# Two mixture-of-experts FFN stages of a macaron block rewritten, on eight cores: gather of tokens, biases, order of the expert layers, load order

## Chip, cores and metric

One Trainium2 chip, one program on all 8 of its cores. The metric is device microseconds of the slowest core, median of several executions.

## What is computed

A macaron block on x of shape (4, 1024, 128): x += 0.5 FFN(LN(x)); x += Attention(LN(x)); x += 0.5 FFN(LN(x)). The FFN lets experts choose tokens:

```python
grouped = x.reshape(b, s // g, g, d)                     # g = 32 tokens per group
logits = jnp.einsum('bntd,des->bntes', grouped, Wc) + bc # 32 experts x 4 sets
logits = logits + tie
perm = (logits == jnp.max(logits, axis=-3, keepdims=True)).astype(x.dtype)
permuted = jnp.einsum('bntd,bntes->bnesd', grouped, perm)
inner = jax.nn.relu(jnp.einsum('bnesd,esdf->bnesf', permuted, W1) + b1)
result_permuted = jnp.einsum('bnesf,esdf->bnesd', inner, W2) + b2
result = jnp.einsum('bnesd,bntes->bntd', result_permuted, perm)
```

Attention: 16 heads of 64, two null keys per head, l2-normed q and k, ALiBi, causal. All is fp32.

## The kernel before

Each core holds one batch element's 1024 tokens and owns 512 of them. `build` loads the inputs (`load`, all on SP's queue), then runs `ffn` on all 8 tiles of 128 tokens (block f1), `attention`, `ffn` on the 4 own tiles (block f2), and the store. Blocks are separated: the next begins when all engines have ended the one before. Between engines there are hand-written semaphores; each engine's order is the program text's.

`ffn`, per half q (`PARTS` = 2, `SIZE` tiles each): VectorE makes the normalised tokens z (`tile_stats`, `rsqrt`, L335); TensorE runs products that keep its clock up (`keep_clock`, L82) and transposes z (L201); ScalarE copies zT (L303); TensorE makes the logits (L208); VectorE adds bias and tie (L345), takes the group maximum (L349) and compares (`permT`, L353); TensorE turns permT back (L214). For the gather, z is split into a high (`zh`, ScalarE L301) and a low part (`zl`, GpSimd L187), rounded fp32r, and the chosen columns are placed by `place` (L283, both engines) into the block-diagonal `taken`, zeroed beforehand (L298), so that one tile takes two 512-column matmuls (L223, L224). `keep_tokens` (L292) copies the tokens to G.

The first layer is 128 small matmuls for (expert, set) with 32 weight columns each (L248), in four blocks of 8 experts, all ahead of the second layer, 32 matmuls (L237). Between them VectorE adds b1 (L371) and ScalarE does four Relu of 32 rows (L316) into hb. In f2 the moving columns are doubled (`TWICE`), from 64 to 128 in the second layer. VectorE adds b2 while it writes R (L364). Then R is transposed tile by tile (L269), copied to Rt by ScalarE and VectorE in turn (L322, L376), given back to the tokens (`give`, L258) and added to x (L380).

In f1, `opening` puts other work in: constants on GpSimd, the null keys' norm on VectorE behind z (`square_null_keys`, which waits for all nine small loads), and behind f1's Relus `split_high` on ScalarE: key_scale and the high part `wh` of the attention's projection weights `w_all` (L1165); GpSimd subtracts for the low part `wl` (L1139), behind the null keys' chain (`null_bias` from `null_dist`, `newton_rsqrt`). fp32 matmuls appear as two records each, fp32r ones and transposes as one.

## Time and profile before

| | us |
|---|---|
| median of 3 runs | 284.13 (284.04 to 284.23) |
| profiled execution | 283.86 |
| span of its slowest core, core 3 | 282.1 |
| spans of the 8 cores | 274.9 to 282.1 |
| TensorE busy / weight loads / VectorE / ScalarE / GpSimd | 241.8 / 212.2 / 197.3 / 160.9 / 103.5 |

All rows are of core 3. Times run from the start of its span. A row's "idle before" is what the engine waited ahead of it, with the releaser; "issue" means that it waited for nothing that the profile shows. The first FFN runs from 0 to 57.2 us, the attention from 57.5, the second FFN from 245.0.

### The profile page before, as it was taken

The numbers are of one execution on the slowest core, as the hardware profiler recorded it, in microseconds if no ns is written. First come the engines' busy times: TensorE is split into PE (matmuls) and PEld (weight loads), VectorE is DVE, ScalarE is ACT, GpSimd is POOL, SyncE is SP. The second block draws the span as 40 slices with busy tenths as digits, with TensorE's granted clock in tenths as the row PEclk, the third lists the DMA queues.
The fourth block names the chain that finished last, engine by engine and source line by source line (L and its number), as shares of the span: only waits on it lengthen the run. The fifth ranks groups of instructions, "written<-read, shape, count | busy, mean of one in ns | idle before, by whom it ended". The sixth has DMA issues, their size and how long they took to land. (4 is left out here: it accounts for less than half of the span.)

```text
span 282.1 us, 7285 instructions; the slowest of 8 cores (274.9 to 282.1 us)
## 1 busy us (share of the span) xinstructions
PE 241.8 (86%) x2727; PEld 212.2 (75%) x2727; DVE 197.3 (70%) x540; ACT 160.9 (57%) x398; POOL 103.5 (37%) x267
## 2 busy tenths in 40 slices
PE   6487378978757999999999999999999978597794
PEld 6355378677745888988988989889889877386682
DVE  2758138478768868989899799798997781537253
ACT  7116292304262895958959959679588572223601
POOL 6141617311073644647537446365370000210000
PEclk9869859979975899999999999999999999569799
DMA  4799800000000000000000000000000000000001
GB/s 94 190 304 297 297 6 0 2 1 0 2 1 0 0 2 2 1 2 5 0 2 2 0 5 0 2 3 0 2 3 0 2 0 2 0 3 0 6 0 41
DMA packets 4100, 9.05 MB, mean 32 GB/s; under 512 B 1504, under 2 KB 3296, under 8 KB 3680
## 3 DMA queue, kind: packets, MB, share of 16 engines
q1 hardware_dynamic: 4064, 8.58, 10.3%
q8 instruction: 22, 0.36, 0.5%
q14 instruction: 14, 0.11, 0.1%
HBM read 8.31 MB, written 0.26 MB: 30 GB/s over the span
## 5 line engine op out<-in xcount | busy, mean ns | idle before, releaser
L830 ACT ACTIVATE a_prob<-a_prob,a_neg_max 128x1024 f32<-128x1024 f32 (+3 forms) x64 | 52.7, 826 | 28.1 <-DVE a_neg_max L923 28.1
L923 DVE CUSTOM_DVE_ANT_0 a_prob<-a_ring,dist,a_null_min 128x512 f32<-128x512 f32 (+1 forms) x64 | 44.6, 735 | 6.7 <-PE a_ring L706 6.7
L714 PE MATMUL a_ring<-ident,a_prob 128*128 128x128 f32 x320 | 41.1, 276 | 1.6 <-DVE a_probT L909 1.6
L714 PEld LDWEIGHTS a_ring<-ident,a_prob 128*128 128x128 f32 x320 | 35.7, 142 | 5.5 <-issue 3.2
L732 PEld LDWEIGHTS a_outT<-a_probT,a_v 128*64 128x64 f32 x640 | 34.8, 137 | 2.6 <-issue 2.6
L732 PE MATMUL a_outT<-a_probT,a_v 128*64 128x128 f32 x640 | 36.7, 274 | 0.0
L621 POOL TENSOR_TENSOR a_square<-a_vectors 128x512 f32<-128x512 f32 x22 | 22.9, 1040 | 28.9 <-ACT a_vectors L851 26.8
L823 ACT COPY a_probT<-a_ring 128x512 f32<-128x512 f32 (+1 forms) x56 | 26.3, 563 | 8.0 <-PE a_ring L714 8.0
L760 PE MATMUL a_ring<-wh,a_xh 128*128 128x256 f32 (+2 forms) x72 | 25.2, 349 | 1.0 <-DVE a_xl L1004 1.0
L909 DVE COPY a_probT<-a_ring 128x512 f32<-128x512 f32 (+1 forms) x40 | 21.7, 577 | 5.8 <-PE a_ring L714 5.8
L597 POOL TENSOR_TENSOR a_unit<-a_vectors,a_rnorm 128x512 f32<-128x512 f32 x22 | 22.4, 1044 | 8.4 <-DVEq L976 6.9
L702 PE MATMUL a_ring<-a_kh,a_qh 64*128 64x512 f32 (+1 forms) x96 | 21.2, 435 | 3.4 <-DVE a_kl L987 1.8
L82 PEld LDWEIGHTS f_ps<-ident 128*128 128x128 f32 x116 | 17.9, 245 | 6.0 <-issue 3.6
L762 PE MATMUL a_ring<-wh,a_xl 128*128 128x256 f32 (+2 forms) x72 | 22.0, 305 | 0.0
L761 PE MATMUL a_ring<-wl,a_xh 128*128 128x256 f32 (+2 forms) x72 | 21.9, 305 | 0.0
L923 DVE CUSTOM_DVE_ANT_0 a_prob<-a_ring,dist,a_half_min 128x512 f32<-128x512 f32 (+1 forms) x32 | 20.4, 675 | 1.1 <-PE a_ring L706 1.1
L942 DVE SCALAR_TENSOR_TENSOR x<-a_ring,a_rtotal,x 128x128 f32<-128x128 f32 x64 | 17.9, 343 | 4.5 <-PE a_ring L741 4.4
L82 PE MATMUL f_ps<-ident 128*128 128x128 f32 x116 | 18.1, 329 | 3.4 <-POOL ident L1114 2.3
L237 PE MATMUL f_ps<-f_hb,w 128*128 128x128 f32 x128 | 18.6, 318 | 0.0
L704 PE MATMUL a_ring<-a_kl,a_qh 64*128 64x512 f32 (+1 forms) x96 | 18.3, 375 | 0.0
L237 PEld LDWEIGHTS f_ps<-f_hb,w 128*128 128x128 f32 x128 | 18.2, 232 | 0.1
L706 PE MATMUL a_ring<-a_kh,a_ql 64*128 64x512 f32 (+1 forms) x96 | 18.2, 374 | 0.0
(171 smaller groups left out, 482.6 us busy)
## 6 DMA issues: line engine op xcount, KB each, us to landing
w<-in_W SPq DMA_DIRECT2D x2, 2048.0 KB, 13.2
w_all<-in_w_qkv SPq DMA_DIRECT2D x1, 1728.0 KB, 22.9
x<-in_x SPq DMA_DIRECT2D x1, 512.0 KB, 5.1
wo<-in_w_out SPq DMA_DIRECT2D x1, 512.0 KB, 18.7
dist<-in_dist SPq DMA_DIRECT2D x1, 512.0 KB, 22.4
wqT<-in_w_qT SPq DMA_DIRECT2D x1, 512.0 KB, 24.3
out_x<-x SPq DMA_DIRECT2D x1, 256.0 KB, 2.4
wc<-in_Wc SPq DMA_DIRECT2D x1, 64.0 KB, 4.1
```

Of the source, the lines that this page charges most:

```text
L82: nc.tensor.matmul(out, ident[:, :], ident[:, :], start=True, stop=True)
L237: ins = nc.tensor.matmul(r_bank(j)[:, P * k:P * k + P], w2[:, e, :], h, start=True, stop=True)
L597: ops.tensor_tensor(unit[:, g, :, :, :], vectors[:, g, :, :, :], rnorm[:, g, :, :].unsqueeze(3).to_broadcast([P, 4, 2, DH]), ALU.mult).the ...
L621: nc.gpsimd.tensor_tensor(square[:, g, :, :, :], part, part, ALU.mult).then_inc(squared[g], 1)
L714: ins = nc.tensor.transpose(bank[:, P * (j % 4):P * (j % 4) + P], prob[t][:, h, P * j:P * j + P], ident[:, :])
L732: ins = nc.tensor.matmul(outT[own[h], P * t:P * t + P], v[r][:, j, own[h]], probT[t][:, h, P * j:P * j + P], start=(j == 0), stop=(j == ke ...
L760: nc.tensor.matmul(out, xh[:, c], high, start=True, stop=False)
L761: nc.tensor.matmul(out, xh[:, c], low, start=False, stop=False)
L762: ins = nc.tensor.matmul(out, xl[:, c], high, start=False, stop=True)
L823: nc.scalar.copy(probT[t][:, h, c:e], bank[:, 0:e - c]).then_inc(freed[k], 1)
L830: nc.scalar.activation(p, p, ACT.Exp, bias=neg_max[a][:, t, h:h + 1], scale=-1.0, accum_out=row_sum[a][:, t, h:h + 1]).then_inc(exp_done[t ...
L923: nc.vector.tensor_tensor_reduce(out=prob[t][:, h, first:end], in0=bank[:, 0:end - first], in1=dist[:, N - wide(t) + first:N - wide(t) + e ...
```

## The change

- Gather: no split, no `taken`. permT is turned back and copied once (`perm`, ScalarE), and each group of 32 tokens is gathered by an fp32 matmul over its own 32 rows, four groups into four PSUM banks. `keep_tokens` copies by bank.
- Biases: b1 by a matmul against columns of the identity that opens each first-layer bank, b2 by a matmul with permT that opens the output banks. b1 and b2 are laid out transposed for it.
- Relu straight from PSUM, two of the four 32-row parts on ScalarE, two on VectorE. R is copied by both in turn.
- Order: logits of half 0 ahead of the transposes of half 1; first and second layer interleaved by blocks of 8 experts; six tiles of R transposed ahead of the first give-back. In f2 the doubled columns go, 8 experts share a bank.
- Loads: the nine small ones go to ScalarE's queue, `w_all` ahead of the expert weights, b1 and b2 ahead of W1 and W2 with a semaphore of their own. `wh` is made in thirds between the copies of zT, then key_scale; `wl` in thirds, ahead of the null keys' chain. In f1 ScalarE so waits for `w_all` behind its first zT copy.

The core of the diff:

```diff
-    OUTER = 4
+    OUTER = 4 * P // (NS * NG)
-    TWICE = max(1, P // (NS * NG))
+    TURNED = 6
+    G_BANKS = ((4, 5, 6, 7), (0, 1, 2, 3))
+    H_BANKS = (4, 5, 6, 0)
+    R_BANKS = (1, 2, 4)
+    Y_BANKS = (7, 3)
+    TURN_BANKS = (5, 6, 0, 1, 2, 4)
...
             for q in range(PARTS):
                 pe.wait_ge(z_ready, q + 1)
...
+                    ins = nc.tensor.transpose(ps[Z_BANKS[q]][:, P * t:P * t + P], z[:, SIZE * q + t, :], ident[:, :])
                 ins.then_inc(zT_full, 1)
+                if loaded and q == 0:
+                    pe.wait_ge(loaded[0], 2 * 16)
+                pe.wait_ge(zT_ready, q + 1)
+                nc.tensor.matmul(ps[LOGIT_BANKS[q]][:, 0:SIZE * P], wc[:, :], zT[:, columns(q)], start=True, stop=True).then_inc(logits, 1)
+            keep_clock(nc, ident, ps[7][:, 0:P], 6)
             for q in range(PARTS):
-                pe.wait_ge(zT_ready, q + 1)
-                nc.tensor.matmul(ps[BANKS[q][0][1]][:, 0:SIZE * P], wc[:, :], zT[:, columns(q)], start=True, stop=True).then_inc(logits, 1)
-            keep_clock(nc, ident, ps[7][:, 0:P], 8)
+                pe.wait_ge(permT_ready, q + 1)
+                for t in range(SIZE):
+                    ins = nc.tensor.transpose(ps[PERM_BANKS[q]][:, P * t:P * t + P], permT[:, SIZE * q + t, :], ident[:, :])
+                ins.then_inc(perm_full, 1)
+            def gather(q):
                 pe.wait_ge(perm_ready, q + 1)
                 for t in range(SIZE):
-                    out = ps[BANKS[q][1][t]]
-                    nc.tensor.matmul(out[:, :], zh[:, SIZE * q + t, :], taken[q][:, t, :, :], start=True, stop=False)
-                    nc.tensor.matmul(out[:, :], zl[:, SIZE * q + t, :], taken[q][:, t, :, :], start=False, stop=True).then_inc(g_full, 1)
+                    for g in range(PER):
+                        rows = slice(GROUP * g, GROUP * g + GROUP)
+                        ins = nc.tensor.matmul(ps[G_BANKS[q][g]][:, P * t:P * t + P], z[rows, SIZE * q + t, :], perm[rows, SIZE * q + t, :], start=True, stop=True)
+                        if t == SIZE - 1:
+                            ins.then_inc(g_full[g], 1)
+            def first_bias(j):
+                nc.tensor.matmul(h_bank(j), b1[:, :], ident[0:NE, INNER * j:INNER * j + INNER].unsqueeze(2).to_broadcast([NE, INNER, NG]), start=True, stop=False)
+            def first(j):
                 for k in range(INNER):
                     e = INNER * j + k
                     for s in range(NS):
+                        ins = nc.tensor.matmul(h_bank(j)[F * s:F * s + F, k, :], w1[:, NS * e + s, :], G[:, NS * e + s, :], start=False, stop=k == INNER - 1)
                 ins.then_inc(h_full, 1)
+            def second(j):
+                for by in ("act", "dve"):
+                    pe.wait_ge(h_by[by], (OUTER * j) // INNER + 1)
+                if j >= len(R_BANKS):
+                    pe.wait_ge(r_by[turn(j - len(R_BANKS))], (j - len(R_BANKS)) // 2 + 1)
+                for k in range(OUTER):
+                    e = OUTER * j + k
+                    ins = nc.tensor.matmul(r_bank(j)[:, NS * NG * k:NS * NG * (k + 1)], w2[:, e, :], hb[:, e, :, :].rearrange("p s n -> p (s n)"), start=True, stop=True)
+                ins.then_inc(r_full, 1)
...
+            def second_bias(q):
+                for t in range(SIZE):
+                    nc.tensor.matmul(ps[Y_BANKS[q]][:, P * t:P * t + P], permT[:, SIZE * q + t, :], b2[:, :], start=t == 0, stop=False)
+            gather(0)
+            gather(1)
+            if loaded:
+                pe.wait_ge(loaded[1], 2 * 16)
+            for by in ("act", "dve"):
+                pe.wait_ge(g_by[by], PER // 2)
+            for j in range(3):
+                first_bias(j)
+            if loaded:
+                pe.wait_ge(loaded[2], 2 * 16)
+            for by in ("act", "dve"):
+                pe.wait_ge(g_by[by], PER)
+            first(0)
+            first(1)
+            first_bias(3)
+            second_bias(0)
+            second_of(0)
+            first(2)
+            second_of(1)
+            first(3)
+            second_of(2)
+            second_of(3)
+            second_bias(1)
...
+            for n, by in enumerate(("act", "dve")):
+                pe.wait_ge(r_by[by], (STEPS - n + 1) // 2)
+            for i in range(min(tiles, TURNED)):
+                turned(i)
+            given = 0
+            for i in range(TURNED, tiles):
+                give(given)
+                turned(i)
+                given += 1
+            for i in range(given, tiles):
+                give(i)
...
+                eng.wait_ge(g_full[g], q + 1)
+                n = SIZE * PER * q + g
+                copies[by](G[:, :, n:n + PER * (SIZE - 1) + 1:PER], ps[G_BANKS[q][g]][:, 0:SIZE * P].rearrange("p (t e) -> p e t", t=SIZE)).then_inc(g_by[by], 1)
...
             for q in range(PARTS):
+                act.wait_ge(zT_full, q + 1)
+                nc.scalar.copy(zT[:, columns(q)], ps[Z_BANKS[q]][:, 0:SIZE * P]).then_inc(zT_ready, 1)
+                if opening:
+                    opening["scalar_between"](act, q)
...
+                nc.scalar.copy(perm[:, part(q), :], ps[PERM_BANKS[q]][:, 0:SIZE * P].rearrange("p (t e) -> p t e", t=SIZE)).then_inc(perm_ready, 1)
...
+                for s in range(NS // 2):
                     rows = slice(F * s, F * s + F)
+                    ins = nc.scalar.activation(hb[rows, mine, s, :], h_bank(j)[rows, :, :], ACT.Relu)
+                ins.then_inc(h_by["act"], 1)
+                while done < STEPS and (OUTER * done) // INNER < j:
+                    if turn(done) == "act":
+                        keep_results("act", act, done)
+                    done += 1
+            for j in range(done, STEPS):
+                if turn(j) == "act":
+                    keep_results("act", act, j)
...
+                for s in range(NS // 2, NS):
+                    rows = slice(F * s, F * s + F)
+                    ins = nc.vector.tensor_scalar(hb[rows, mine, s, :], h_bank(j)[rows, :, :], 0.0, None, ALU.max)
...
+            sp.dma_start(w_all[:, :, :, :], d["w_qkv"]).then_inc(qkv_loaded, 16)
+            for to, name in ((b1, "b1"), (b2, "b2")):
+                sp.dma_start(to[:], d[name]).then_inc(biases_loaded, 16)
+            for to, name in ((w1, "W1"), (w2, "W2")):
                 sp.dma_start(to[:], d[name]).then_inc(experts_loaded, 16)
...
+        def load_small(act):
+            nc.scalar.dma_start(gcol[:, :], d["gamma"].unsqueeze(1)).then_inc(small_loaded, 16)
+            nc.scalar.dma_start(qs[:, :], d["q_scale"].unsqueeze(0).to_broadcast([P, DH])).then_inc(small_loaded, 16)
+            nc.scalar.dma_start(ks[:, :], d["k_scale"].unsqueeze(0).to_broadcast([P, DH])).then_inc(small_loaded, 16)
...
+            for n in range(3):
+                pool.wait_ge(qkv_high, n + 1)
+                pairs = slice(3 * n, 3 * n + 3)
+                nc.gpsimd.tensor_tensor(wl[:, pairs, :, :], w_all[:, pairs, :, :], wh[:, pairs, :, :].bitcast(F32), ALU.subtract)
...
+        def split_high(act, q):
             act.wait_ge(qkv_loaded, 16)
-            nc.scalar.copy(wh[:, :, :, :], w_all[:, :, :, :]).then_inc(qkv_high, 1)
+            pairs = slice(3 * q, 3 * q + 3)
+            nc.scalar.copy(wh[:, pairs, :, :], w_all[:, pairs, :, :]).then_inc(qkv_high, 1)
+            if q == 1:
+                pairs = slice(6, HP + 1)
+                nc.scalar.copy(wh[:, pairs, :, :], w_all[:, pairs, :, :]).then_inc(qkv_high, 1)
+                act.wait_ge(slopes_made, 1)
+                act.wait_ge(null_squared, 1)
+                for h in range(2):
+                    nc.scalar.activation(key_scale[DH * h:DH * h + DH, :], slope_inv[DH * h:DH * h + DH, :, h], ACT.Copy, scale=scales[DH * h:DH * h + DH, 0:1])
```

## Rows read from the trace of the kernel before

**Rows 1.** Busy time by stage: start:end, length, PE, PEld, DVE, ACT, POOL, PEclk, DMA, GB/s

```profile
24.06:28.80 4.74, 3.95 (x17) 2.91 (x17) 4.08 (x6) 3.18 (x6) 1.70 (x8) 1.00 0.96 307
28.80:38.11 9.31, 3.45 (x256) 3.14 (x257) 1.27 (x3) 4.70 (x12) 5.22 (x24) 0.71 0.59 209
38.11:48.96 10.85, 9.69 (x71) 9.50 (x64) 8.06 (x9) 5.59 (x8) 4.71 (x1) 0.78 0.01 2
260.39:265.07 4.68, 2.63 (x257) 2.46 (x257) 0.88 (x3) 3.35 (x11) 0.00 (x0) 0.97 0.02 5
```

**Rows 2.** Chain of waits, second FFN: start us, us, what

```profile
245.07 7.37 PE f_ps L82 x38
...
262.45 2.05 issue
...
265.14 8.84 PE f_ps L237 x64
...
278.38 0.42 DVE x L380
```

**Rows 3.** TensorE's timeline, first FFN: start us, us, line, tiles, count, idle before

```profile
28.80 1.25 PE L248 MATMUL f_ps<-f_G,w 128*32 128x32 f32 x120 [0.78 <-DVE f_G L292]
34.12 1.94 PE L248 MATMUL f_ps<-f_G,w 128*32 128x32 f32 x128 [4.07 <-issue]
37.84 0.34 PE L248 MATMUL f_ps<-f_G,w 128*32 128x32 f32 x8 [1.79 <-issue]
38.11 9.69 PE L237 MATMUL f_ps<-f_hb,w 128*128 128x128 f32 x64
```

**Rows 4.** Page: DMA queue, packets, MB, share; and issues with median us to landing

```profile
q8 instruction: 22, 0.36, 0.5%
...
w<-in_W SPq DMA_DIRECT2D x2, 2048.0 KB, 13.2
...
ks_col<-in_k_scale SPq DMA_DIRECT2D x2, 0.2 KB, 3.3
```

**Rows 5.** Timeline of all engines, first FFN up to the choice

```profile
5.98 1.64 DVE L70 BATCH_NORM_STATS2 f_bn<-x 128x6 f32<-128x128 f32 x8 [3.88 <-DMA x<-in_x]
...
15.56 3.61 PE L208 MATMUL f_ps<-f_zT,wc 128*128 128x512 f32 x4
...
19.21 0.75 DVE L345 SCALAR_TENSOR_TENSOR f_L<-f_ps,bcol,tie 128x512 f32<-128x512 f32 x1 [0.85 <-PE f_ps L208]
19.88 1.27 DVE L349 TENSOR_REDUCE f_top<-f_L 128x16 f32<-128x512 f32 x2
21.06 1.28 DVE L353 TENSOR_TENSOR f_permT<-f_L,f_top 128x512 f32<-128x512 f32 x2
```

**Rows 6.** One line's instructions: durations ns min/median/max, first and last start

```profile
L335 DVE TENSOR_SCALAR f_z<-x,f_mv,f_rstd x12: 339/340/1397, 11.4 to 250.4; 128x128 f32<-128x128 f32 x12
```

**Rows 7.** Timeline of all engines, splitting the projection weights

```profile
41.03 3.07 ACT L1165 CAST wh<-w_all 128x3456 fp32r<-128x3456 f32 x1
...
44.25 7.54 POOL L1139 TENSOR_TENSOR wl<-w_all,wh 128x3456 fp32r<-128x3456 f32 x1 [7.27 <-ACT wh L1165]
```

**Rows 8.** Groups by line, first FFN: busy us, mean ns of one, idle before

```profile
L316 ACT ACTIVATE f_hb<-f_raw 32x256 f32<-32x256 f32 x16 | 6.6, 414 | 5.6 <-DVE f_raw L371 5.4
...
L292 DVE COPY f_G<-f_ps 128x512 f32<-128x512 f32 x4 | 2.8, 692 | 0.6 <-PE f_ps L224 0.5
...
L292 ACT COPY f_G<-f_ps 128x512 f32<-128x512 f32 x4 | 2.3, 587 | 0.9 <-PE f_ps L224 0.9
```

**Rows 9.** TensorE's timeline in the attention

```profile
112.84 1.05 PE L741 MATMUL a_ring<-wo,a_oT 64*128 64x128 f32 x16
```

**Rows 10.** Timeline of all engines, turning R in the first FFN

```profile
48.97 1.53 PE L269 MATMUL f_ps<-ident,f_R 128*128 128x128 f32 x12 [1.17 <-DVE f_R L364]
...
55.85 1.32 DVE L380 SCALAR_TENSOR_TENSOR x<-f_ps,x 128x512 f32<-128x512 f32 x2
```

**Rows 11.** TensorE's timeline, start of the attention

```profile
58.22 2.00 PE L792 MATMUL a_ring<-a_null_keys,wqT 128*128 128x4 f32 x16 [0.44 <-ACT a_null_keys L880]
```

More of the change, by code:

```diff
@@ L87, in ffn @@
     wc, bcol, w1, b1, w2, b2 = weights
-    NE = b1.shape[1]
-    ES = b2.shape[1]
+    NE = b1.shape[0]
+    ES = b2.shape[0]
     NS = ES // NE
@@ L115, in ffn @@
         permT = sb("permT", [P, tiles, P])
+        perm = sb("perm", [P, tiles, P])
         bn = sb("bn", [P, tiles, 6])
@@ L127, in ffn @@
         top = sb("top", [P, NG])
-        zero = sb("zero", [P, P])
-        taken = [sb(f"taken{q}", [P, SIZE, PER, P], F32R) for q in range(PARTS)]
-        raw = sb("raw", [P, NE, NG])
         R = sb("R", [P, NG, ES])
@@ L183, in _ @@
             nc.gpsimd.memset(hb[:, :, :, :], 0.0).then_inc(hb_zeroed, 1)
-            for q in range(PARTS):
-                pool.wait_ge(z_high, q + 1)
-                nc.gpsimd.tensor_tensor(zl[:, part(q), :], z[:, part(q), :], zh[:, part(q), :].bitcast(F32), ALU.subtract).then_inc(z_low, 1)
             if opening:
@@ L228, in second @@
-            def second(j):
-                pe.wait_ge(h_ready, (OUTER * j) // INNER + 1)
-                if j >= len(R_BANKS):
-                    pe.wait_ge(r_kept, j - len(R_BANKS) + 1)
-                for k in range(OUTER):
-                    e = OUTER * j + k
-                    h = twice(hb[:, e, :, :].rearrange("p s n -> p (s n)"), NS * NG)
-                    ins = nc.tensor.matmul(r_bank(j)[:, P * k:P * k + P], w2[:, e, :], h, start=True, stop=True)
-                ins.then_inc(r_full, 1)
@@ L241, in _ @@
-            pe.wait_ge(g_kept, tiles)
-            if loaded:
-                pe.wait_ge(loaded[1], 4 * 16)
-            for j in range(INNER_STEPS):
+                    for g in range(PER):
[3 more added lines that the diff above has]
+                            ins.then_inc(g_full[g], 1)
@@ L247, in _ @@
                     for s in range(NS):
-                        ins = nc.tensor.matmul(h_bank(j)[F * s:F * s + F, k, :], w1[:, NS * e + s, :], twice(G[:, NS * e + s, :], NG), start=True, stop=True)
+                        ins = nc.tensor.matmul(h_bank(j)[F * s:F * s + F, k, :], w1[:, NS * e + s, :], G[:, NS * e + s, :], start=False, stop=k == INNER - 1)
                 ins.then_inc(h_full, 1)
-            for j in range(STEPS):
-                second(j)
+            def second(j):
[7 more added lines that the diff above has]
+                ins.then_inc(r_full, 1)
@@ new lines, in second_of @@
+            def second_of(block):
+                for j in range(STEPS):
+                    if (OUTER * j) // INNER == block:
+                        second(j)
+            def second_bias(q):
[7 more added lines that the diff above has]
+                pe.wait_ge(g_by[by], PER // 2)
@@ new lines, in _, with turned @@
+            for j in range(3):
[15 more added lines that the diff above has]
+            second_bias(1)
+            def turned(i):
+                if i >= TURNED:
+                    pe.wait_ge(rt_by[turn(i - TURNED)], (i - TURNED) // 2 + 1)
+                for g in range(PER):
+                    ins = nc.tensor.transpose(t_bank(i)[:, P * g:P * g + P], R[:, PER * i + g, :], ident[:, :])
+                ins.then_inc(rt_full, 1)
@@ L260, in give @@
+                if t == SIZE - 1:
                     ins.then_inc(y_full, 1)
-            pe.wait_ge(r_kept, STEPS)
-            for i in range(tiles):
-                if i >= 4:
-                    pe.wait_ge(rt_by[i % 2], (i - 4) // 2 + 1)
-                for g in range(PER):
-                    ins = nc.tensor.transpose(ps[i % 4][:, P * g:P * g + P], R[:, PER * i + g, :], ident[:, :])
-                ins.then_inc(rt_full, 1)
-                if i >= 2:
-                    give(i - 2)
@@ L273, in _ @@
-            give(tiles - 2)
-            give(tiles - 1)
-        def place(ops, eng, q, of, done):
-            eng.wait_ge(perm_full, q + 1)
-            chosen = ps[BANKS[q][0][2]]
-            copy = {"act": nc.scalar.copy, "dve": nc.vector.tensor_copy}[ops]
-            for g in of:
-                rows = slice(GROUP * g, GROUP * g + GROUP)
-                ins = copy(taken[q][rows, :, g, :], chosen[rows, 0:SIZE * P].rearrange("p (t e) -> p t e", t=SIZE))
-            ins.then_inc(done, 1)
```

167 lines of the change are left out of this document (62 added, 105 removed).

## Prediction

> **What bounds the kernel now.** I read the table by stages first. It shows where each FFN spends its time and at what granted clock: in the first FFN the stage of the first expert layer takes 9.31 us with TensorE busy for only 3.45 of them and VectorE for 1.27, and the DMA rings are nearly full (0.96) until it starts [rows 1]. Then the chain of waits, which in the second FFN is all TensorE but for short hand-overs: 7.37 us of clock-keeping products, a piece called "issue" of 2.05 us inside the first layer, 8.84 us of second layer [rows 2]. Last the timeline of TensorE in the first layer: 120 matmuls in 1.25 us, 4.07 us of nothing, 128 in 1.94 us, 1.79 us of nothing, 8 more, and only then the second layer [rows 3]. The two stalls have no releaser, and 128 matmuls with 128 weight loads lie between them. The page shows a queue of instructions with 22 loads of 0.36 MB in all, 16.4 KB each [rows 4]. I read this as code loading: blocks of 256 instructions, of which the small matmuls (10 ns each) run faster than one is fetched. From the first matmul of a block to the end of the stall it took 1.3+4.07 = 5.4 us while the weights were loading, 1.94+1.79 = 3.7 us after them, and in the second FFN 1.2+2.05 = 3.3 us. So the two FFNs are bounded by a serial chain on TensorE with hand-overs, by 7.9 us of stalls, and early on by VectorE's chain from the landing of x. The attention between them (57.5 to 245.0) is not touched; I let it keep its length.
>
> **The first FFN up to the gathered tokens.** Removed: the splits of z (ScalarE, GpSimd), the zeroed `taken`, its 8 placements on each side, 16 matmuls of 512 columns. Added: 32 calls, so 64 records (an fp32 matmul is two), with 32 rows each.
> - *Loads.* The nine small loads go to ScalarE's queue, SP issues `w_all` behind x, `Wc` and `bc`. That is nine issues of some 0.5 us less ahead of the weights. The small loads now share the rings with x: nothing shows the price; between 0 and 1 us, I take 0.3, so statistics start at 6.3 instead of 5.98 [rows 5].
> - *z.* One of the 12 z instructions took 1397 ns, the median is 340 [rows 6]; it lies beside GpSimd's subtraction for `zl`, which goes. Gain 1.05: the second half of z is ready at 13.85.
> - *Logits.* They were 4 records in 3.61 us [rows 5], 1.8 per half at the lower clock. Half 0 now goes ahead (about 16.5), but half 1's transposes queue behind it: 17.4, copy 18.0, logits 19.1 to 20.0 by the clock. Before, both were through at 19.2. VectorE's three steps for half 1 (0.75+0.64+0.64) end at 21.1 to 22.0 instead of 22.3 [rows 5]. ScalarE has `wh` in between, in thirds of 3.07/3 = 1.0 us [rows 7]: the first hides while TensorE does logits 0, the others and `key_scale` end near 21, before the chosen columns are turned back. Its new wait for `w_all` holds up the copies of zT: `w_all` starts some 5 us earlier than W1 did and has nothing but x ahead, so I put it at 11, needed at 14.6.
> - *wl on GpSimd.* It moves from 44.25 to about 16 to 24, in three pieces of 7.54/3 = 2.5 us [rows 7], over VectorE's equality test, which reads two SBUF tensors. The z row shows that VectorE can be held for a whole GpSimd instruction. Bounds 0 to 2.5 us; I take 0.4, since the piece of that moment is nearly over by my times. The Trainium skill, "SBUF — State Buffer", Who interferes with whom, says just this: a VectorE instruction with two SBUF inputs contends with a GpSimd instruction that reads SBUF, and the first to issue holds the port to its end. By that rule the price would be one remainder, or a remainder and a further piece.
> - *Turn back and gather.* 6 instead of 8 clock-keeping products; permT ready 22.3, turned 23.0, one ScalarE copy (0.59, [rows 8]) 23.6, gather of half 1, 32 records. Not in this trace; nearest is Y, matmuls with 64 rows whose heads alternate row halves: 16 in 1.05 us, 66 ns each [rows 9], where full-height ones take 8.84/64 = 138 ns [rows 2]. With four row groups, 33 to 66 ns: 1.0 to 2.1 us, I take 1.5. End 25.3; each engine then has two copies left, 2 x 0.69 [rows 8], where before they ran beside the matmuls. G ready 26.8.
>
> Before, the first layer started at 28.80 [rows 3]: 2.0 us gained. W1 and W2 (13.2 us median to landing [rows 4]) have 1.7 MB more ahead but start 5 us sooner; W2 should land near 25.5, just hidden.
>
> **The two layers of the first FFN.** Removed: the step that adds b1 on VectorE, in series with four Relu of 0.41 [rows 8] on ScalarE, now two Relu on each engine straight from PSUM. Records: first layer still 256, second 64, biases 8 and 16 new. Sum from 26.8: four blocks of first layer 4 x 0.8 (64 records at 10 to 15 ns); second layer 64 x 0.138 = 8.9 (9.69 before [rows 3], in a stage with a mean clock of 0.78 [rows 1], so part of it at 1.2 GHz); biases that don't hide in the wait for G 0.4+1.1+1.1; some eight changes of tile shape 0.6. Stalls: the 50 more pairs ahead move the block border from matmul 120 of the layer to about 70, and the block starts inside the gather, so most of the 5.4 us runs under work: 0.3 left; the next has 5 us of work: 0.4. A second-layer step waits for a bank of three whose copy stands behind the last Relu: 0.6. Total 3.2+8.9+2.6+0.6+0.7+0.6 = 16.6: R starts to be turned at 43.4, not 48.97 [rows 10]. Before it was 20.2 us, so 3.6 gained, 5 of it stalls, less what the biases add.
>
> **Turning R.** Before, transposes and give-backs took turns over a ring of four banks, each waiting for a copy: 8.2 us from 48.97 to 57.17, 7.5 of them on TensorE, 0.94 a tile [rows 10]. Now six tiles go first: 24 x 0.127 = 3.0, two rounds of 0.95, six give-backs of about 0.2 and the tail, 6.4; last update 0.7: 7.1. Gain 1.1. The first FFN gives 2.0+3.6+1.1 = 6.7; x is ready at about 50.5. GpSimd's chain (null keys) ends near 37, `wqT` near 32, both before.
>
> **The second FFN.** The 7.37 us of products stay and still end after z is ready. Logits in series cost 0.5 more and two products fewer give 0.5 back; the placements (two in series on each engine) become one copy of half the width, so the gather starts at about 257.4, much as before. It is 16+16 records, 0.8 each and overlapping the last copy, done at 258.9, then 0.7 of copies: G ready at 259.6 in the old time, where the first layer started at 260.39 [rows 1]: 0.8. Second layer: 64 records with 64 columns instead of 128. Bound above by 138 ns, below by 125, the rate of full weight loads with 4 moving columns [rows 11]; I take 128, 8.2 us. First layer 2.6; biases 0.3+0.55+0.55; shapes 0.6; stall: the border moves by 94 pairs to about matmul 120, and its block starts only just before the layer, so 3.3-0.5-1.2 = 1.6 remain. With 0.35 of the last copy of R that the bias doesn't cover: 8.2+2.6+1.4+0.6+1.6+0.35 = 14.75, against 14.25 before. Turning four tiles and the last update takes 3.6, before 4.15 (to the end of the last row in [rows 2]). Together 0.8-0.5+0.5 = 0.8 gained.
>
> **Sum.** 6.7+0.8 = 7.5 of the span of 282.1: 274.6. The profiled execution took 283.86, 1.76 around the span: 276.4. It lies 0.27 under the median of 284.13, so 276.6.
>
> **Rivals.**
> 1. *GpSimd holds VectorE, or `w_all`'s copies hold ScalarE.* If the equality test of half 1 loses against a whole further piece, +2.5; if the gather runs at 66 ns with its tail, +1.5 in the two; low clock through the second layer +1. Any two give 279 to 281. For it: the 1397 ns row. Against: the delay is partly eaten by W2's landing. Chance 0.23 for 278.7 to 283.5.
> 2. *Better.* Gather at 33 ns, no stall left in either FFN (2.3), second FFN 3 us shorter: 272 to 274.5. For it: every border could fall inside the second layer. Chance 0.14.
> 3. *Slower: small loads behind large ones.* VectorE waits for all nine before it takes the logits. They landed in 3.3 us from issue on an empty ring [rows 4]. On the second queue some 16 to 24 small packets of each ring meet w_all, W1 and W2. If they get through only with W2, near 25.5, VectorE stands from 14 to 26, does both halves in a row (4.2), and G is ready at 34.5 instead of 26.8: 7.7+0.9 (clock) more, 285. It decides from about 24 us on; up to 16.5 it costs nothing. Against: w_all is only 8 rows of 13.5 KB a ring, and a code load from another queue got in within the 5.4 us above, 2.1 more than in the second FFN. If each small packet waited for one large row (0.7 us, of 307 GB/s over 16 rings [rows 1]), 8 would pass during w_all and the rest beside the small rows of b1 and b2: landed at 12.5 to 16. The Trainium skill, "DMA: Bandwidth & Descriptors", Queues, rings and completion order, has this alternation: each DMA engine goes round robin between its queues by packets. Chance 0.07.
> 4. *The row groups don't overlap.* Then each half of the gather is 4.4 us, +5.9 and +2.4: 285. Against: 66 ns in [rows 9]. 0.02 slower, 0.01 same.
>
> **Numbers.** Forecast (274.5 to 278.7) 0.50, better 0.14, rival 1 0.23, within 0.2% 0.04, slower 0.09. Faster 0.87. 0.2% is 0.57 us, about what a measurement of this kernel can tell from no change. The range leaves out half of "better", the slow cases and the top of rival 1: 272.8 to 281.5.
>
> **What would show it.** Right: no "issue" idle over 1 us in the first layer of the first FFN, one of 1 to 2 us in the second; last z at 340 ns; gather records under 66 ns apart; attention starting at 50 to 52. Wrong: VectorE idle on a small load before the logits (3), an equality test over 1 us (1), gather at 138 ns (4), more stalls elsewhere because code blocks shifted by some 70 pairs, which would move the attention's length by more than 1 us.

## The result, and the profile after

| | before | after |
|---|---|---|
| median | 284.12 us, 4 runs (284.04 to 284.23) | 300.58 us, 4 runs (298.95 to 301.44) |
| profiled execution | 283.86 | 300.03 |
| span of the slowest core | 282.1 (core 3) | 297.9 (core 5) |
| first FFN, up to the attention | 57.5 | 63.0 |
| attention | 187.6 | 190.1 |
| second FFN and store | 37.1 | 44.8 |

The ratio is 1.062 (95% interval 1.055 to 1.069), the quotient of the two medians 1.058: 16.5 us slower, where 7.5 us faster was forecast. In some executions one die runs slow as a whole; medians here and below are over all executions, ratios and their intervals over the others alone, so that a ratio need not be the quotient of two medians. The slowest core lost 5.5 us in the first FFN, 2.5 in the attention and 7.7 in the second FFN.

VectorE's timeline on core 5, first FFN, with the idle time and its releaser in brackets:

```profile
10.51 2.14 DVE L368 TENSOR_SCALAR f_z<-x,f_mv,f_rstd 128x128 f32<-128x128 f32 x8 [0.15 <-DVEq L39]
25.75 0.22 DVE L1180 TENSOR_TENSOR nsq<-nk 64x64 f32<-64x64 f32 x1 [13.10 <-DMA ks_col<-in_k_scale]
...
30.05 0.69 DVE L384 TENSOR_TENSOR f_permT<-f_L,f_top 128x512 f32<-128x512 f32 x1
```

VectorE stands 13.1 us for the last of the nine small loads. The second comparison, at 21.06 to 22.3 before [rows 5], ends at 30.7. The last normalised tile took no 1.4 us this time (8 in 2.14, as forecast). All cores show the wait: the squares start at 23.5 to 25.9 us, before at 13.1 to 14.6.

TensorE's timeline on the same core:

```profile
28.69 1.12 PE L198 MATMUL f_ps<-ident,f_permT 128*128 128x128 f32 x4 [9.16 <-DVE f_permT L384]
...
31.84 3.80 PE L207 MATMUL f_ps<-f_perm,f_z 32*128 32x128 f32 x64
36.22 2.90 PE L213 MATMUL f_ps<-ident,b 32*128 32x256 f32 x6 [0.58 <-DVE f_G L309]
39.04 1.94 PE L220 MATMUL f_ps<-f_G,w 128*32 128x32 f32 x128
...
43.92 3.47 PE L232 MATMUL f_ps<-f_hb,w 128*128 128x128 f32 x16
...
50.70 3.84 PE L232 MATMUL f_ps<-f_hb,w 128*128 128x128 f32 x32
...
55.75 2.81 PE L278 MATMUL f_ps<-ident,f_R 128*128 128x128 f32 x24 [0.32 <-DVE f_R L316]
```

The first layer starts 10.2 us later than before [rows 3], R is turned 6.8 us later [rows 10]: the interleaved layers gave 3.5 back. The stalls of 4.07 and 1.79 us [rows 3] are gone. The whole gather runs at 1.2 GHz here: the granted clock is low from 23.2 to 47.1 us.

The page's DMA issues (KB each, median us to landing), and below them the DMA queues from 16 to 24 us (packets, MB, share of 16 engines):

```profile
w<-in_W SPq DMA_DIRECT2D x2, 2048.0 KB, 19.9
w_all<-in_w_qkv SPq DMA_DIRECT2D x1, 1728.0 KB, 13.0
...
ks_col<-in_k_scale ACTq DMA_DIRECT2D x2, 0.2 KB, 15.0
```

```profile
DMA packets 331, 2.56 MB, mean 320 GB/s; under 512 B 175, under 2 KB 175, under 8 KB 175
q1 hardware_dynamic: 172, 2.56, 101.5%
q10 hardware_dynamic: 159, 0.00, 1.1%
```

q10 is ScalarE's queue. In these 8 us it moved 159 packets of 4 bytes beside 331-175 = 156 rows of 16 KB: one small packet for one large row. Their times show the alternation too: behind 157 of the 159, a packet of the other queue starts within 15 ns. In all q10 had 912 packets, 57 for each of 16 rings. The 0.2 KB of ks_col are 4-byte elements, landed in 3.3 us before [rows 4], in 15.0 now.

The chain of waits of the second FFN on core 5, and then on core 6, one of two cores on which it took 32.5 and 33.8 us instead of 44.4 to 45.5:

```profile
267.95 1.20 PE f_ps L220 x78
269.15 2.11 issue
...
272.62 3.31 PE f_ps L232 x16
...
276.92 3.61 PE f_ps L232 x16
...
281.51 7.03 PE f_ps L232 x32
...
288.57 1.04 DVE f_R L316
```

```profile
265.20 1.24 PE f_ps L220 x84
...
267.49 1.73 PE f_ps L232 x16
...
269.89 1.93 PE f_ps L232 x16
...
272.49 3.73 PE f_ps L232 x32
```

Core 5 stalls 2.11 us inside the first layer and then needs 13.95 us for the 64 records of the second, 218 ns each. Core 6 runs the same code without the stall, 115 ns each (1.73+1.93+3.73 us). The windows (length, busy times, PEclk, DMA) show the clock behind it, of core 5 in the first layer and then the second, and of core 6 in the second:

```profile
268.00:272.60 4.60, 2.49 (x136) 2.26 (x136) 1.17 (x4) 1.07 (x4) 0.00 (x0) 0.98 0.03 7
272.60:289.70 17.10, 16.89 (x197) 16.28 (x195) 3.26 (x6) 3.11 (x6) 0.00 (x0) 0.50 0.01 1
```

```profile
266.44:276.21 9.77, 9.77 (x200) 9.46 (x201) 2.99 (x8) 3.61 (x9) 0.00 (x0) 1.00 0.02 3
```

A busy TensorE stays at 1.2 GHz for the whole second layer; on five of the six cores with the stall the low stretch lasts 20.5 us from there (27.3 on the sixth, where it began 1.5 us ahead of the stall). Before, the slowest core had the same stall [rows 2] and a low stretch of 3.4 us, the other seven stalled 1.7 to 2.2 us and kept 2.4 GHz. The window of the second layer before, core 3:

```profile
265.07:274.64 9.57, 8.89 (x70) 8.70 (x65) 5.08 (x9) 1.56 (x6) 0.00 (x0) 0.84 0.01 2
```

### The profile page after: what moved, and what is told of

Its sections match the earlier page's. It is cut to its first block and busy times, and to the rows that moved or that the text cites. A ratio compares the mean times of both kernels' runs of the same rounds, so it can differ in the third digit from the quotient of the medians.

```text
span 297.9 us, 7465 instructions; the slowest of 8 cores (284.0 to 297.9 us)
## 1 busy us (share of the span) xinstructions
PE 257.8 (87%) x2831; PEld 228.9 (77%) x2831; DVE 190.9 (64%) x532; ACT 154.0 (52%) x380; POOL 99.9 (34%) x263
## 5 line engine op out<-in xcount | busy, mean ns | idle before, releaser
L789 PE MATMUL a_ring<-wh,a_xh 128*128 128x256 f32 (+2 forms) x72 | 25.5, 354 | 1.3 <-DVE a_xl L1033 1.2
L232 PE MATMUL f_ps<-f_hb,w 128*128 128x128 f32 (+1 forms) x128 | 23.6, 366 | 0.0
L232 PEld LDWEIGHTS f_ps<-f_hb,w 128*128 128x128 f32 x128 | 22.8, 278 | 0.2
L82 PEld LDWEIGHTS f_ps<-ident 128*128 128x128 f32 x108 | 17.1, 250 | 5.3 <-issue 3.1
L952 DVE CUSTOM_DVE_ANT_0 a_prob<-a_ring,dist,a_half_min 128x512 f32<-128x512 f32 (+1 forms) x32 | 20.5, 674 | 1.1 <-PE a_ring L735 0.9
L82 PE MATMUL f_ps<-ident 128*128 128x128 f32 x108 | 17.5, 336 | 3.2 <-POOL ident L1148 2.2
L800 PE MATMUL a_ring<-ident,a_unit 128*128 128x128 f32 x96 | 15.8, 292 | 3.3 <-DVE a_unit L626 3.3
```

The lines of the kernel that those rows point to most:

```text
L82: nc.tensor.matmul(out, ident[:, :], ident[:, :], start=True, stop=True)
L232: ins = nc.tensor.matmul(r_bank(j)[:, NS * NG * k:NS * NG * (k + 1)], w2[:, e, :], hb[:, e, :, :].rearrange("p s n -> p (s n)"), start=Tru ...
L789: nc.tensor.matmul(out, xh[:, c], high, start=True, stop=False)
L952: nc.vector.tensor_tensor_reduce(out=prob[t][:, h, first:end], in0=bank[:, 0:end - first], in1=dist[:, N - wide(t) + first:N - wide(t) + e ...
```

## Experiments

Two theories. A: the small loads, interleaved with large rows on another queue, hold VectorE. B: after the stall the second layer with its 64 moving columns stays at 1.2 GHz, where with 128 it returned to 2.4. The rivals stand in the expectations. Ratios are to the kernel before, measured beside each version on the same chip; there it had medians of 283.5 to 284.9.

**Small loads back on SP.**

```diff
-            nc.scalar.dma_start(gcol[:, :], d["gamma"].unsqueeze(1)).then_inc(small_loaded, 16)
+            sp.dma_start(gcol[:, :], d["gamma"].unsqueeze(1)).then_inc(small_loaded, 16)
... (all nine, ahead of w_all)
```

> The changed kernel with one part undone: the nine small loads are issued by SP again, behind bc and ahead of w_all. Theory A (small rows on the second queue wait behind the large rows of w_all, W1 and W2): the 10 to 13 us in which VectorE waits for ks_col are gone, the small loads land near 9 us, the equality tests end near 22, the gather starts near 24 instead of 32, and the attention starts at 52 to 54 instead of 56.6 to 63. The second FFN keeps its 45 us on most cores. Time 292 to 294. Rival (the shared rings only hid a later wait, for w_all or for W2): the gather starts earlier but the first layer not before about 34, the attention starts at 57 or later, time 297 or more.

Measured: 293.47 us, ratio 1.040 (1.024 to 1.057, a wide interval). VectorE's wait for ks_col is gone: squares at 12.4 to 14.0. The attention starts at 53.8 to 56.5, later than the 52 to 54 expected, but on the mean of the cores at 55.4 instead of 60.2. New waits follow. ScalarE, VectorE and TensorE on core 4:

```profile
18.08 1.15 ACT L1203 CAST wh<-w_all 128x1152 fp32r<-128x1152 f32 x1 [3.71 <-DMA w_all<-in_w_qkv]
...
22.44 2.62 DVE L382 TENSOR_TENSOR f_permT<-f_L,f_top 128x512 f32<-128x512 f32 x1
...
32.28 1.94 PE L220 MATMUL f_ps<-f_G,w 128*32 128x32 f32 x128 [1.61 <-DMA w<-in_W]
```

ScalarE's wait for w_all delays the second copy of zT. GpSimd then works on `wl` while VectorE compares, and the comparison takes 2.62 us instead of 0.69. That is the mechanism of my first rival, at 1.0 to 1.9 us by core, where it had 2.5 for a whole further piece. The first layer waits for W, behind w_all.

**128 moving columns in the second FFN.**

```diff
-    OUTER = 4 * P // (NS * NG)
+    OUTER = 4
+    WIDE = max(1, P // (NS * NG))
...
+                    h = h.unsqueeze(1).to_broadcast([P, WIDE, NS * NG]) if WIDE > 1 else h
+                    ins = nc.tensor.matmul(r_bank(j)[:, P * k:P * k + P], w2[:, e, :], h, start=True, stop=True)
```

> The changed kernel with one part undone: in the second FFN the second layer multiplies 128 moving columns (its 64 doubled, as before) with four experts to a bank. Theory B (with 64 columns TensorE stays at 1.2 GHz once the stall has dropped it; with 128 it returns): the code stall of about 2 us stays, the low clock after it lasts 3 to 4 us instead of 20, records of the second layer take 138 ns for most of it, the second FFN takes 33 to 36 us on all cores instead of 45 on six of them, time 289 to 291. Rival (the stall or the 32-row gather holds the clock down, whatever the columns): the low clock lasts some 20 us as well, the second FFN stays at 44 us or more, time 300.

Measured: 295.07 us, 1.040 (1.030 to 1.050), where 289 to 291 was expected. The second FFN took 32.2 to 40.2 us instead of 33 to 36: faster than with 64 columns, but not as fast as expected. Core 7, the chain and then the windows of the stall and of what follows it:

```profile
268.41 2.48 issue
...
272.51 3.11 PE f_ps L235 x16
...
276.29 1.98 PE f_ps L235 x16
...
278.94 3.78 PE f_ps L235 x32
```

```profile
268.41:270.90 2.49, 0.01 (x3) 0.01 (x1) 0.26 (x1) 0.18 (x1) 0.00 (x0) 1.00 0.00 0
270.90:283.00 12.10, 12.10 (x211) 11.61 (x210) 3.84 (x10) 4.01 (x10) 0.00 (x0) 0.86 0.01 3
```

The stall is there, the clock falls, and it is back after 16 records. Of the seven cores that stalled, the low stretch lasted 3.4 us on four, 6.8 on two and 10.2 on one; on two of them it began ahead of the stall. None had the 20 us of the rival.

**Both.**

> Both of the parts undone together: small loads on SP ahead of w_all, 128 moving columns in the second FFN's second layer. If both theories hold and their costs are independent (7 us and 10 us), 281 to 283, a little faster than the kernel before, since the interleaving and the fewer code stalls of the first FFN then show. If the layout of the gather's copies (0.99 us each where they took 0.59 and 0.69) and the biases eat the gain, 284 to 285.

Measured: 286.38 us, 1.012 (1.003 to 1.022), above both expectations. From 1.062, A's repair took 0.022, B's 0.022, both together 0.050; the intervals allow that the two are independent. Together they account for some 14 of the 16.5 us. The second FFN is still 37.4 to 39.7 us, before it was 34.1 to 37.1, and w_all still stands in front of the expert weights.

**The kernel before with 64 columns** (one edit, `TWICE = 1`; it also halves the first layer's moving columns, to 16).

> The kernel before with one part of the change alone: no doubled columns in the second FFN, so 64 moving columns in the second layer and 16 in the first. Theory B: behind its stall of 2.05 us the low clock lasts through the second layer, whose 64 records take about 220 ns instead of 138: 4 to 6 us more plus the turning of R, time 288 to 293. Rival (columns have no part in it): 283 to 284, as half the columns can only save time.

Measured: 291.40 us, 1.033 (1.022 to 1.043). Cores 6 and 2:

```profile
259.74 2.56 issue
262.31 0.74 PE f_ps L248 x41
263.05 13.86 PE f_ps L237 x64
```

```profile
261.40 2.44 issue
263.84 0.54 PE f_ps L248 x39
264.38 7.30 PE f_ps L237 x64
```

Both stall alike; on four cores the clock falls and stays low (217 ns a record on core 6, for 17.1 to 20.5 us), on four it doesn't (114). So the columns alone cost the kernel before 3.3%, 9.3 us. A stall doesn't always take the clock, and its length doesn't decide: 2.66 us didn't on one core, 1.95 did on another.

**Products ahead of the narrow second layer**, in the changed kernel.

```diff
             second_bias(0)
+            if not opening:
+                keep_clock(nc, ident, ps[3][:, 0:P], 12)
             second_of(0)
```

> The changed kernel, small loads still on ScalarE's queue, with one edit in the second FFN: 12 products of 128 columns (24 records) on a free bank between the bias of the output and the second layer, which keeps its 64 columns. Theory B (after the stall in the first layer TensorE is at 1.2 GHz, and matmuls with 64 columns don't bring it back, though they hold it where it never fell, as on the cores without a stall): the low stretch shrinks from 20.5 us to 3.4 to 6.8, the second layer runs at 110 to 120 ns a record afterwards; the products cost 3 to 5 us, the second FFN takes 37 to 41 us instead of 44.4 to 45.5, 294 to 297 us in all. Rival (64 columns can't hold it either after a stall): low stretch of 10 us or more after a short high one, 46 us or more.

Measured: 296.44 us, 1.046 (1.042 to 1.051). The windows of core 2, stall, products, second layer:

```profile
267.65:271.09 3.44, 1.35 (x17) 1.19 (x16) 0.85 (x3) 0.72 (x3) 0.00 (x0) 0.97 0.02 5
271.09:275.37 4.28, 4.28 (x27) 4.28 (x26) 0.00 (x0) 0.00 (x0) 0.00 (x0) 0.62 0.00 0
275.37:284.09 8.72, 8.72 (x194) 8.53 (x194) 2.22 (x5) 3.00 (x6) 0.00 (x0) 1.00 0.01 2
```

Theory B holds in both halves: with the products of 128 columns the clock comes back (low for 3.4 us on five of the six cores that lost it, 6.8 on the other) and the layer with 64 columns keeps it. The second FFN takes 37.1 to 40.5 us with 4.3 us of useless work in it.

**The kernel before with the small loads on ScalarE's queue.**

> The kernel before with one edit: the nine small loads are issued by ScalarE at the start instead of by SP behind x; all else as before. Theory A (the small loads, issued by ScalarE beside SP's large ones, land late, and VectorE waits for them ahead of the logits): VectorE's squares of the null keys start at 19 to 25 us instead of 13 to 14.6, the attention starts 3 to 8 us later, 288 to 292 us in all. Rival (they land late only since w_all follows x directly, which is not so here: Wc, bc and W1 follow): squares start by 16, time within 1 us of before, and w_all's place is the cause.

Measured: 287.78 us, 1.011 (1.006 to 1.016). On core 4:

```profile
23.67 0.22 DVE L1148 TENSOR_TENSOR nsq<-nk 64x64 f32<-64x64 f32 x1 [8.91 <-DMA ks_col<-in_k_scale]
```

The squares start at 22.5 to 24.8 us: the rival, that w_all's place is to blame, is out. But the attention starts only 3.4 us later on the mean, and the time is just under the 288 to 292 expected. The first layer now has one stall on each core, 1.9 to 2.3 us, where it had two, 2.7 to 5.0 and 1.5 to 2.9 (4.07 and 1.79 on core 3 [rows 3]). I read this as weights and code arriving while VectorE stood; no run tests it.

**The readers moved, the loads left.**

```diff
                 keep_tokens("dve", dve, q, range(1, PER, 2))
+            if opening:
+                opening["vector_later"](dve)
... (and key_scale behind ScalarE's second block of Relu)
```

> The changed kernel with the two readers of the small loads moved and the loads left where they are: VectorE's squares of the null keys behind its copies of G, ScalarE's key_scale behind its second block of Relu. If it is the place of the wait that costs: permT at 17 to 19 us as with the loads on SP, attention from 54 to 57, 292 to 296 us. If late issuing or slow rings hold up w_all, x or ScalarE as well, the attention starts at 58 or later. The second FFN is not touched: 42 to 46 us on most cores.

Measured: 292.22 us, 1.029 (1.022 to 1.037). The attention starts at 51.8 to 55.0, sooner than expected and sooner than with the loads on SP. VectorE no longer idles ahead of the squares, so the slow landing costs nothing here; and SP issues w_all at 2.4 us instead of 7.5.

**w_all last** (with small loads on SP and 128 columns).

```diff
-            sp.dma_start(w_all[:, :, :, :], d["w_qkv"]).then_inc(qkv_loaded, 16)
             for to, name in ((b1, "b1"), (b2, "b2")):
...
             sp.dma_start(null_dist[:, :, :], d["null_dist"]).then_inc(null_loaded, 16)
+            sp.dma_start(w_all[:, :, :, :], d["w_qkv"]).then_inc(qkv_loaded, 16)
... (wh behind the second block of Relu, wl behind the null keys)
```

> The changed kernel with the small loads on SP and 128 moving columns in the second FFN (as in the run with both), and w_all loaded behind the expert weights and null_dist; ScalarE makes wh behind its second block of Relu, GpSimd wl behind the null keys. If w_all in front is what held up ScalarE's copies of zT (2.9 to 4.3 us), the comparison of half 1 (1.7 us) and the first layer (2 us of waiting for W): first layer of the first FFN from 26 to 28 us instead of 31.7, attention from 50 to 52 instead of 54.6 to 56.5, 281.5 to 284 us. If wh and wl then end too late: attention's projections wait, same as the run with both, 286. The second FFN stays at 37 to 39 us.

Measured: 282.67 us, 0.998 (0.994 to 1.003), as expected. Attention from 49.7 to 53.8, a wider spread than the 50 to 52 expected. The comparison of half 1 takes 0.69 us on all cores, now that GpSimd makes wl elsewhere: that is what had stretched it. The edit moves three things at once, w_all's place in the queue, wh and wl; what each is worth is not separated.

**The same with the second FFN of before.**

> The same first FFN as in the run with the projection weights loaded last, but the second FFN wholly that of the kernel before (both layouts of b1 and b2 are loaded). If the rewritten second FFN is a loss even with 128 moving columns: 34 to 35.5 us in place of 37 to 39, and 278 to 281 us in all, 3 less than the run beside it. If only the attention and code blocks shift, the two are within 1 us.

Measured: 281.13 us, 0.991 (0.988 to 0.995), 1.5 us below the run beside it, where 3 was expected. Second FFN 34.7 to 37.8 us. So the rewritten one is a small loss even with 128 columns. Two things showed in the first FFN, TensorE on cores 3 and 6:

```profile
12.53 1.12 PE L188 MATMUL f_ps<-ident,f_z 128*128 128x128 f32 x4 [3.30 <-DVE f_z L367]
```

```profile
27.48 1.94 PE L220 MATMUL f_ps<-f_G,w 128*32 128x32 f32 x128 [3.52 <-DMA w<-in_W]
```

Core 3 idles 3.3 us ahead of z and runs at 1.2 GHz; core 6 doesn't, and waits for W.

**G ordered by group, so that copies write neighbours.**

```diff
-                n = SIZE * PER * q + g
-                copies[by](G[:, :, n:n + PER * (SIZE - 1) + 1:PER], ...
+                n = tiles * g + SIZE * q
+                copies[by](G[:, :, n:n + SIZE], ...
```

> The kernel with w_all last and the second FFN of before, with one more edit: in the first FFN the gathered tokens stand in G ordered by group of the tile, then tile, so that a copy out of PSUM writes runs of 4 neighbouring columns (as in the kernel before) instead of every fourth. Theory (the stride of the writes makes the copies 0.98 us, where before took 0.59 on ScalarE and 0.69 on VectorE): 0.59 and 0.69 again, the first layer 1.0 to 1.4 us sooner where it doesn't wait for W, 280 to 281 us. If the reads from PSUM, not the writes, set the time: still 0.98 and no change. R is copied as now, 1.05 us each.

Measured: 280.19 us, 0.986 (0.981 to 0.992), not to be told from the run before this. Groups of G's copies (busy, mean ns | idle), first in the kernel ahead of this edit, then with it, both on core 5:

```profile
L309 ACT COPY f_G<-f_ps 128x512 f32<-128x512 f32 x4 | 4.0, 1197 | 0.8 <-PE f_ps L207 0.8
L309 DVE COPY f_G<-f_ps 128x512 f32<-128x512 f32 x4 | 4.0, 1147 | 2.6 <-PE f_ps L207 2.6
```

```profile
L309 DVE COPY f_G<-f_ps 128x512 f32<-128x512 f32 x4 | 2.5, 682 | 1.9 <-PE f_ps L207 1.9
L309 ACT COPY f_G<-f_ps 128x512 f32<-128x512 f32 x4 | 2.1, 600 | 0.5 <-PE f_ps L207 0.5
```

The writes set the copy's time. Over all cores, writing every fourth element (16 bytes apart) took 1138 to 1213 ns on ScalarE and 1088 to 1174 on VectorE, runs of four 600 and 683. The Trainium skill, "SBUF — State Buffer", Door 1, says that accesses within a 16-byte line run at full bandwidth and each crossing costs; by that, a stride of 16 bytes crosses at every element, and the trace agrees.

**8 more products ahead of z**, alone:

> The kernel with w_all last and the second FFN of before, with 8 more clock-keeping products (16 records) at the start of the first FFN. On five of eight cores of that kernel TensorE stood 3.3 us before the transposes of z and ran at 1.2 GHz for 6.8 to 10.2 us from 12.5 to 14.5 us on (G copied from 23.7 to 25.0 us), on the other cores it didn't (20.2 to 22.7). If the gap is what costs the clock: no low stretch starts between 12 and 15 us, G from 20.5 to 22.5 on all cores, and where W (landed at 27.5) doesn't hold it the first layer starts up to 2 us sooner: 279.5 to 281 us. If W holds all cores: within 0.5 us of 281.1. If the products outlast z: 1 us slower.

Measured: 281.40 us, 0.986 (0.978 to 0.995). No low stretch before the gather, G from 20.3 to 21.6 us on all cores, but the first layer then starts with W: no gain to be told.

The edit shows something else. In the second FFN, whose code is untouched, the stall of about 2 us moved on all eight cores, from record 219 of TensorE in that stage (in the first layer) to record 331 (in the second), 112 records later. With blocks of 256 instructions, 128 pairs of weight load and matmul, the 16 pairs added ahead pull each border 16 earlier, and the next one lies 128-16 = 112 later. This is the best evidence here that the stalls are code loading. The second FFN is no shorter for it: 35.4 to 37.5 us.

**Group order and products together.**

> Group order of G and 8 more products together, small loads still issued by SP ahead of the expert weights. The first layer then waits for W on all cores (27 to 28 us): attention from 50 to 52 us on all cores, 279 to 280.5 us.

Measured: 279.49 us, 0.982 (0.976 to 0.988), as expected and not to be told from either edit alone. Attention from 49.8 to 53.7, later than expected.

**The same with the small loads on ScalarE's queue and late readers.**

> As the run before it, but the nine small loads are issued by ScalarE as in the changed kernel and their readers stand late (squares of the null keys behind VectorE's copies of G, key_scale behind ScalarE's second block of Relu), so that SP issues W1 and W2 some 4 us sooner. If SP's issues set when W lands: W landed at 23 to 25 us, first layer from 24 to 26, attention from 48 to 50, 277 to 279 us. If the rings' bytes set it: W at 27 again and no gain. If the small loads disturb x or the bias of the logits: slower.

Measured: 279.59 us, 0.984 (0.978 to 0.990), where 277 to 279 was expected. W's last row is through at 22.2 to 24.9 us instead of 24.1 to 27.2, the attention starts at 47.2 to 51.9, some 2 us sooner. No gain: the attention took 185.9 to 190.2 us instead of 184.6 to 188.6.

**The thirds of wh spread** over three later places of ScalarE, the version with the lowest time:

```diff
-                if opening and j == 1:
-                    for q in range(PARTS):
-                        opening["scalar_between"](act, q)
-                    opening["scalar_later"](act)
+                if opening and j >= 2:
+                    opening["scalar_between"](act, j - 2)
... (the last third behind the next copy of R, key_scale behind the last)
```

> The last run (weights soonest) with the three thirds of wh spread: one behind ScalarE's third block of Relu, one behind the fourth, one behind the next copy of R, key_scale behind the last copy of R. There ScalarE stood 2.05 us for w_all ahead of its first copy of R, TensorE 0.73 us for that copy. If ScalarE's order is what holds the first FFN: attention from 46.5 to 50 us and 278 to 279 us. If the thirds now delay copies of R one by one, or wl ends behind the start of the attention: the same 279.6 or slower. Since the attention took up to 190 us where it started early, a gain of 2 us may shrink to under 1.

Measured: 278.22 us, 0.980 (0.976 to 0.985) of the kernel before, which took 283.60 beside it. The interval overlaps those of the two versions ahead. Attention from 47.7 to 49.6 us, on the mean of the cores 1.7 us sooner than in the last run. What is left, core 2:

```profile
32.03 0.58 PE L220 MATMUL f_ps<-f_G,w 128*32 128x32 f32 x36 [2.87 <-issue]
```

And the length of the attention (184.7 on core 0, 188.9 on core 5) goes with the granted clock of its first 50 us, core 5 first:

```profile
50.00:100.00 50.00, 41.77 (x300) 36.58 (x302) 36.46 (x106) 24.64 (x69) 17.21 (x35) 0.80 0.00 1
```

```profile
50.00:100.00 50.00, 41.31 (x351) 37.02 (x352) 38.84 (x116) 26.56 (x73) 18.63 (x41) 0.93 0.00 1
```

## Why the prediction was wrong, step by step

The forecast had 274.6 us for the slowest core's span; it was 297.9. Of these 23.3 us, 12.2 lie in the first FFN, 2.5 in the attention and 8.5 in the second FFN. Two terms failed. The larger is the loads, sized at 0.3 us: VectorE's wait for the small loads made G ready at 37.9 instead of 26.8 and started the first layer at 39.04. The other is the second FFN's second layer, sized at 8.2 us by records of 128 ns: at 1.2 GHz it took 14.0, 218 ns each. Runs with each part undone and both undone bear out both.

- **Loads, "nothing shows the price; between 0 and 1 us, I take 0.3": the first step that failed.** x itself: 0.4 us later on the mean of the cores, as said. But the price of the move was VectorE's wait of 13.1 us. Rival 3 named place and mechanism and had 0.07. Its working failed at a count: "some 16 to 24 small packets of each ring"; there were 57, and the traffic showed one per large row, as assumed. At 8 us 31 were left on each ring (493 of q10 in all). Some 20 of them passed by 16 us, the last 10 beside 16 KB rows at 0.8 us each: landed at 25.7 us, where the range was 12.5 to 16. Most of the count could have been had ahead: a column of 64 or 128 elements of 4 bytes is as many packets. The rival had VectorE to 26 us, which is what happened, and G ready at 34.5; it was 37.9, since the gather ran at 1.2 GHz and the copies of G took longer than forecast. So even this rival's 285 us priced the wait too low.
- **w_all at 11 us, "needed at 14.6".** It landed at 15.4. Hidden here behind the wait for ks_col; with that repaired, and w_all issued later, ScalarE stood 2.9 to 5.4 us for it.
- **"W2 should land near 25.5".** Its last row was through at 27.7 to 29.2. W1 was issued at 4.9 us, 2.6 sooner than before and not 5: while ScalarE issued too, SP's issues of the biases and W took 1.0 to 1.4 us each. Hidden here too.
- **wl over the comparison, 0 to 2.5, took 0.4.** Here 0, since VectorE came after; 1.0 to 1.9 us (a comparison of 1.7 to 2.6) once it came in time, and 0.69 again with wl moved.
- **Gather, 33 to 66 ns, took 47.** 59 at 1.2 GHz, 32 (64 in 2.07 us) at 2.4. Rival 4 is out.
- **Copies of G, "2 x 0.69".** Mis-sized: two take 2.0 us with the strided writes. The row was taken from copies that write neighbours [rows 8].
- **Two layers of the first FFN, 16.6.** 39.04 to 55.75 is 16.7, with the first 8 us of it at 1.2 GHz (0.51 of full clock up to 47.3). That the sum came out is luck: the biases in it took 4.4 us, most of that at 1.2 GHz, where 2.6 were forecast, and neither the stalls (0.7) nor the waits for a bank (0.6) came. Later versions have stalls again, 0.3 to 2.9 us, at other places. The first bias is 2.9 us, at 1.2 GHz.
- **Turning R, 7.1.** 55.75 to about 62.6: 6.9. Right.
- **Second FFN, "64 records with 64 columns: bound above by 138 ns, below by 125": the second step that failed.** On the slow side it is 218 ns, 14.0 us instead of 8.2; on the fast side 115, so both bounds were wrong. The 138 ns came from a layer that began with some 3 us at 1.2 GHz and went on at 2.4; seven of the eight cores before took 116. Neither bound was a rate at 1.2 GHz throughout, while the forecast itself held a stall of 1.6 us just ahead. Rival 1 did name "low clock through the second layer", at 1 us: it cost 5.8. That the doubled columns might be what kept the low stretch short was not asked.
- **The rest of the second FFN.** Stall 2.1 (1.6 forecast). From z to the first layer 7.7 us, before 7.9: 0.25 gained, not 0.8. Turning and the last update 5.2 us on core 5, 3.8 on core 6 at 2.4 GHz, 3.6 forecast. The copy of R ahead is 1.04 us, where 0.60 stood before and 0.35 was counted. The loss of 1.5 us against the second FFN of before may lie in this copy and the biases; no run separates them.
- **Attention unchanged.** 187.1 to 190.2 us by core, 184.5 to 190.0 before: 2.4 more on the mean, the criterion of "more than 1 us" met. The prediction gave shifted code blocks as the reason; no run shows that. What rows show is the granted clock of the attention's first 50 us: before, the core at 0.93 took 184.5 us and the one at 0.76 took 190.0; in the changed kernel five of eight are at 0.76 or 0.80. That the clock is the cause is not tested.

A gain of the forecast's size can be had in the first FFN: in the last version the attention starts at 48.4 us on the mean of the cores, before at 56.0, 7.6 sooner (6.7 forecast). That the numbers are near is in part luck, since this version loads w_all last, has moved readers, another order of G and 8 more products. No rival joined VectorE's wait with a second layer at 1.2 GHz: rivals 1 and 3 held one each, both priced too low.

What stays open: why the code block of the second FFN's first layer comes 2 to 3 us sooner on some cores of one program than on others (its load starts 1.4 to 1.6 us ahead of the first layer on the two cores without a stall, 0.9 to 1.5 us behind it on the six with one), and when a stall takes the clock (on all six stalled cores of the changed kernel, though on one the clock fell ahead of it; on four of eight with the one edit, on one of eight before).

## To carry to other kernels

These small loads cost by their number of packets and the rows beside them, not by their bytes; count the elements of each column, and put its reader where nothing waits behind it. Cost a stage behind a stall at 1.2 GHz too, and before a broadcast that seems to waste columns is taken out, ask what the clock of that stage does without it. Move a large load ahead only if its first reader's queue can afford to stand for it.

## What the runs showed of the hardware that was not expected

- The second layer with 64 moving columns ran at 1.2 GHz to its end after a stall, with TensorE busy for 16.89 of 17.10 us; behind 24 records of 128 columns the same layer ran at 2.4 GHz.
- One 4-byte packet passed for one 16 KB row: 0.2 KB took 15.0 us. The Trainium skill, "DMA: Bandwidth & Descriptors", Queues, rings and completion order, says that each DMA engine goes round robin between its queues, and that it takes some 9 to 17 descriptors from one before it turns to the next. The trace agrees on the alternation; but each of its small packets is followed by one large row (159 beside 156), so if the profile's packets are those descriptors, the turn here was one, and the measurement decides.
- A copy of 512 columns out of PSUM took 600 ns on ScalarE and 682 on VectorE with runs of four in the write, 1197 and 1147 with every fourth.
- A VectorE comparison beside GpSimd's subtraction took 1.7 to 2.6 us instead of 0.69.
- A stall of TensorE in the second FFN moved by 112 records on all cores when 16 records were added in the first FFN.
